# A two-pass graph network with a normalised row stream: degree products in three row groups, and the stream's stores issued by ScalarE

### Which function is being tuned?

```python
deg = segment_sum(ones, dst); has_msg = (deg > 0)[:, None]
for t in range(2):
    m = concatenate([h[src], h[dst]], -1) @ W_msg[t].T + b_msg[t]
    agg = segment_sum(m, dst)
    gi = agg @ W_ih[t].T + b_ih[t]
    gh = h @ W_hh[t].T + b_hh[t]
    r = sigmoid(ir + hr); z = sigmoid(iz + hz)
    n = tanh(inn + r * hn)
    h = where(has_msg, (1 - z) * n + z * h, h)
return layernorm(x + h)          # rows without an edge: layernorm(2 x)
```

### Which lines change?

The three degree products of a step no longer read the same six rows of the array. `degl` and `WB` are held three times, at partitions 0, 32 and 64, and the products for psR, psI and psZ take one copy each. For this `degl` is loaded with three transfers of six rows a step in place of two of three rows, and the bias rows are prepared over 70 partitions in place of 6. The stores of the row stream move from SyncE to ScalarE: the first piece applied in a step is stored behind `tanh` of that step, the others at the start of the next step. SyncE keeps the loads.

```diff
+GROUPS = 3
+BR = (GROUPS - 1) * 32 + 6
-        degl = [sb(f"degl{k}", [6, SLOTS], BF16) for k in range(3)]
+        degl = [sb(f"degl{k}", [GROUPS * 32, SLOTS], BF16) for k in range(3)]
-        WB = [sb(f"WB{t}", [6, 3 * P], BF16) for t in range(2)]
+        WB = [sb(f"WB{t}", [BR, 3 * P], BF16) for t in range(2)]
+        def group(i):
+            return slice(32 * i, 32 * i + 6)
...
-                for r in (1, 2):
-                    sp.dma_start(degl[d][3 * (r - 1):3 * r, :],
-                                 rows_d[r:r + 1, cols(b)].broadcast_to([3, SLOTS])).then_inc(degl_in[d], 16)
+                for i in range(GROUPS):
+                    sp.dma_start(degl[d][32 * i:32 * i + 6, :],
+                                 bass.AP(rows_d.tensor, EP + b * SLOTS, [[EP, 2], [0, 3], [1, SLOTS]]))\
+                      .then_inc(degl_in[d], 16)
...
             def stream(g):
-                loads = [s for s in range(SUBS) if STAT_STEP[s] == g + 1]
-                stores = [s for s in range(SUBS) if APPLY_STEP[s] == g]
-                for n in range(max(len(loads), len(stores))):
-                    for s in loads[n:n + 1]:
-                        ln_load(s)
-                    for s in stores[n:n + 1]:
-                        ln_store(s)
+                for s in range(SUBS):
+                    if STAT_STEP[s] == g + 1:
+                        ln_load(s)
...
-                nc.tensor.matmul(psR[:, :], WB[t][:, r_], degl[d][:, :], start=False, stop=True).then_inc(r_done, 1)
+                nc.tensor.matmul(psR[:, :], WB[t][group(0), r_], degl[d][group(0), :], start=False, stop=True).then_inc(r_done, 1)
...
-                nc.tensor.matmul(psI[:, :], WB[t][:, n_], degl[d][:, :], start=True, stop=False)
+                nc.tensor.matmul(psI[:, :], WB[t][group(1), n_], degl[d][group(1), :], start=True, stop=False)
...
-                nc.tensor.matmul(psZ[:, :], WB[t][:, z_], degl[d][:, :], start=True, stop=False)
+                nc.tensor.matmul(psZ[:, :], WB[t][group(2), z_], degl[d][group(2), :], start=True, stop=False)
...
+            def ln_store(g, first):
+                pieces = [s for s in range(SUBS) if APPLY_STEP[s] == g]
+                for s in pieces[0:1] if first else pieces[1:]:
+                    k = s % LN_RING
+                    act.wait_ge(ln_done, s + 1)
+                    nc.scalar.dma_start(sub_rows(out, s), lnbuf[k][0:sub_p(s)]).then_inc(ln_out[k], 16)
...
             for b in range(NB):
                 if 1 <= b < LAST:
                     evac_h(b + 1)
+                ln_store(b - 1, False)
                 spare(b)
                 ln_apply(b, 0, 4)
                 sigmoid_r(b)
                 search(b)
                 ln_apply(b, 4, 10)
                 tanh(b)
+                ln_store(b, True)
                 ln_apply(b, 10, 14)
...
             for b in range(NB):
                 g = NB + b
                 search(g)
+                ln_store(g - 1, False)
                 ln_apply(g, 0, 4)
                 sigmoid_r(g)
                 if b >= 3:
                     f_apply(b - 3)
                 ln_apply(g, 4, 10)
                 tanh(g)
+                ln_store(g, True)
                 ln_apply(g, 10, None)
```

More of the change, by code:

```diff
@@ L156, in build @@
         wihT = [over_h1(2 * 3 * P).rearrange("p (c g) -> p c g", c=2) for _ in range(2)]
-        bm_rep = [over_h1(2 * 6).rearrange("p (c r) -> p c r", c=2) for _ in range(2)]
+        bm_rep = [over_h1(2 * BR).rearrange("p (c r) -> p c r", c=2) for _ in range(2)]
         bias_f = over_h1(3 * P)
@@ L347, in ln_load @@
                 sp.dma_start(lnbuf[k][0:sub_p(s)], sub_rows(x, s)).then_inc(ln_in[k], 16)
[L349 to L352, removed]
             def spill(b):
@@ L519, in mult_bias @@
                 for c in range(2):
-                    last = nc.tensor.matmul(to[0:6, 0:3 * P], bm_rep[t][:, c, :], wihT[t][:, c, :],
+                    last = nc.tensor.matmul(to[0:BR, 0:3 * P], bm_rep[t][:, c, :], wihT[t][:, c, :],
                                             start=(c == 0), stop=(c == 1))
@@ L585, in gates @@
                 nc.tensor.matmul(psR[:, :], WD[t][:, r_], dhT[v][:, :], start=False, stop=False)
-                pe.wait_ge(degl_in[d], (g // 3 + 1) * 32)
+                pe.wait_ge(degl_in[d], (g // 3 + 1) * 16 * GROUPS)
                 if b == 0:
                     pe.wait_ge(w_ready, t + 1)
-                nc.tensor.matmul(psR[:, :], WB[t][:, r_], degl[d][:, :], start=False, stop=True).then_inc(r_done, 1)
+                nc.tensor.matmul(psR[:, :], WB[t][group(0), r_], degl[d][group(0), :], start=False, stop=True).then_inc(r_done, 1)
                 if g >= 1:
                     pe.wait_ge(npre_done, g)
-                nc.tensor.matmul(psI[:, :], WB[t][:, n_], degl[d][:, :], start=True, stop=False)
+                nc.tensor.matmul(psI[:, :], WB[t][group(1), n_], degl[d][group(1), :], start=True, stop=False)
                 if g >= 1:
                     pe.wait_ge(z_ready, g)
-                nc.tensor.matmul(psZ[:, :], WB[t][:, z_], degl[d][:, :], start=True, stop=False)
+                nc.tensor.matmul(psZ[:, :], WB[t][group(2), z_], degl[d][group(2), :], start=True, stop=False)
                 if g >= 1:
@@ L864, in _ @@
             nc.vector.memset(carry[0:1, 0:1], 0.0)
+            nc.vector.memset(sel[0:BR, :], 0.0)
             for a in (f_src, f_dst, near[:, 1, :]):
@@ L904, in _ @@
                     last = nc.vector.tensor_copy(bm_rep[t][:, c, :],
-                                                 bcol[:, 2 * t + c:2 * t + c + 1].broadcast_to([P, 6]))
+                                                 bcol[:, 2 * t + c:2 * t + c + 1].broadcast_to([P, BR]))
             last.then_inc(bm_ready, 1)
@@ L940, in _ @@
             dve.wait_ge(consts, 2)
-            link(nc.vector.tensor_tensor(sel[0:6, 0:3], ident[0:6, 0:3], ident[0:6, 3:6], ALU.add))
+            for i in range(GROUPS):
+                one = ident[group(i), 32 * i:32 * i + 6]
+                last = nc.vector.tensor_tensor(sel[group(i), 0:3], one[:, 0:3], one[:, 3:6], ALU.add)
+            link(last)
             def gate_bias(t):
@@ L950, in bias_rows @@
                 if t == 1:
-                    take(bias_f[0:6, :], psV[0:6, 0:3 * P], n)
+                    take(bias_f[0:BR, :], psV[0:BR, 0:3 * P], n)
                 dve.wait_ge(w_taken, n)
@@ L954, in bias_rows @@
                 for k in range(3):
-                    link(nc.vector.tensor_copy(part[k][0:6, :], rem[0:6, :]))
+                    link(nc.vector.tensor_copy(part[k][0:BR, :], rem[0:BR, :]))
                     if k < 2:
-                        link(nc.vector.tensor_tensor(rest[k][0:6, :], rem[0:6, :], part[k][0:6, :], ALU.subtract))
+                        link(nc.vector.tensor_tensor(rest[k][0:BR, :], rem[0:BR, :], part[k][0:BR, :], ALU.subtract))
                         rem = rest[k]
[L959 to L965, removed]
+                link(nc.vector.tensor_scalar(pick[0][0:BR, :], part[0][0:BR, :], sel[0:BR, 0:1], None, ALU.mult))
+                link(nc.vector.scalar_tensor_tensor(out=pick[1][0:BR, :], in0=part[1][0:BR, :], scalar=sel[0:BR, 1:2],
+                                                    in1=pick[0][0:BR, :], op0=ALU.mult, op1=ALU.add))
+                return nc.vector.scalar_tensor_tensor(out=WB[t][:, :], in0=part[2][0:BR, :], scalar=sel[0:BR, 2:3],
+                                                      in1=pick[1][0:BR, :], op0=ALU.mult, op1=ALU.add)
+            take(bias_f[0:BR, :], psR[0:BR, 0:3 * P], 3)
             for t in range(2):
```

### What did one profiled run look like?

One profiled execution on the slowest core, in us unless ns is written; L12 is line 12 of the kernel. 1 busy time (PEld: TensorE's weight loads), 2 busy tenths in 40 slices (PEclk: granted clock), 3 DMA queues, 4 the chain that ended last, 5 costly groups with the idle time before them and its releaser, 6 DMA issues.

```text
span 1109.7 us, 15479 instructions
## 1 busy us (share of the span) xinstructions
PE 1037.3 (93%) x3895; PEld 503.4 (45%) x3895; DVE 866.7 (78%) x2172; ACT 763.0 (69%) x1904; POOL 790.9 (71%) x791
## 2 busy tenths in 40 slices
PE   4899999999999999999959899999999999999990
PEld 2444454445454454544424444444544454454440
DVE  4889988888878888788847887777877877878862
ACT  1396887999988999889957765555556555554331
POOL 6777777777777777775027377777777777777775
PEclk9899999999999999999979999999999999999995
DMA  6799899999999999999867544344334434333310
GB/s 208 240 313 362 286 311 340 314 375 347 318 341 320 362 348 337 323 331 349 294 225 226 168 125 114 115 128 120 116 119 122 116 118 126 117 112 100 104 53 30
DMA packets 125229, 246.04 MB, mean 222 GB/s; under 512 B 25742, under 2 KB 62521, under 8 KB 125140
## 3 DMA queue, kind: packets, MB, share of 16 engines
q1 hardware_dynamic: 96820, 193.47, 50.7%
q0 software_dynamic: 25088, 49.87, 15.3%
q10 hardware_dynamic: 3232, 1.72, 0.6%
HBM read 143.64 MB, written 102.88 MB: 222 GB/s over the span
## 4 chain that ended last, share of the span: by engine, by line
PE 50%; ACT 20%; DVE 18%; issue 7%; DMA 3%; POOL 1%; SPq 1%; ACTq 0%; DVEq 0%; POOLq 0%
ACT lnbuf L771 11%; PE psN L598 5%; DVE st L881 4%; PE psI L599 4%; PE psI L600 4%; PE psR L581 4%; PE psR L583 4%; PE psZ L603 4%; PE psR L585 4%; PE psZ L605 4%; PE psZ L604 4%; PE psV L633 2%; PE psS L558 2%; ACT psV L793 2%; PE psH L619 2%
## 5 line engine op out<-in xcount | busy, mean ns | idle before, releaser
L771 ACT ACTIVATE lnbuf<-lnbuf,small 128x128 f32<-128x128 f32 (+1 forms) x784 | 321.7, 488 | 13.8 <-DVE small L1038 13.7
L445 POOL DMA_INDIRECT srcbuf<-h_rows,pos x196 | 193.1, 985 | 113.2 <-DMA h_rows<-rows 53.7
L477 POOL DMA_INDIRECT out_rows<-h,idx x196 | 201.1, 1026 | 75.6 <-issue 52.5
L445 POOL DMA_INDIRECT dstbuf<-in_x,idx x192 | 194.8, 1015 | 58.5 <-issue 57.0
L445 POOL DMA_INDIRECT srcbuf<-in_x,idx x192 | 192.5, 1003 | 60.0 <-issue 57.0
L757 ACT ACTIVATE rn<-rn,bias 128x512 f32<-128x512 f32 x98 | 70.7, 722 | 127.6 <-DVE rn L1001 127.2
L881 DVE BATCH_NORM_STATS2 st<-lnbuf 128x6 f32<-128x256 f32 x392 | 148.1, 419 | 1.9 <-DMA lnbuf<-in_x 1.8
L745 ACT ACTIVATE rn<-psR,bias 128x512 f32<-128x512 f32 x98 | 66.7, 681 | 93.4 <-PE psR L589 78.1
L977 DVE TENSOR_TENSOR_SCAN aT<-same,aT,psS 128x512 f32<-128x512 bf16 x96 | 122.1, 1272 | 1.8 <-PE psS L558 1.8
L752 ACT ACTIVATE zz<-psZ,bias 128x512 f32<-128x512 f32 x98 | 66.5, 679 | 69.1 <-PE psZ L605 69.1
L1015 DVE TENSOR_TENSOR dd<-zz,dd 128x512 f32<-128x512 f32 x98 | 67.4, 688 | 55.0 <-ACT zz L752 54.9
(11 more groups left out here) (189 smaller groups left out, 1827.2 us busy)
## 6 DMA issues: line engine op xcount, KB each, us to landing
lnbuf<-in_x SPq DMA_DIRECT2D x97, 512.0 KB, 7.4
out_rows<-lnbuf SPq DMA_DIRECT2D x97, 512.0 KB, 6.6
same<-rows_d SPq DMA_DIRECT2D x98, 128.0 KB
deg_rep<-deg_d SPq DMA_DIRECT2D x98, 128.0 KB
h_rows<-srcbuf SPq DMA_DIRECT2D x49, 256.0 KB
xd_spill<-dstbuf SPq DMA_DIRECT2D x49, 256.0 KB, 5.2
h_rows<-rows SPq DMA_DIRECT2D x49, 256.0 KB
dstbuf<-xd_spill SPq DMA_DIRECT2D x49, 256.0 KB, 2.7
```

The costliest lines, as they stand in the source:

```text
L445: nc.gpsimd.indirect_dma_start(out=buf[:, tcol(t)], out_offset=None, in_=rows_of, in_offset=bass.IndirectOffsetOnAxis(ap=index(t), axis=0) ...
L477: nc.gpsimd.indirect_dma_start(out=out, out_offset=bass.IndirectOffsetOnAxis(ap=idx[:, 2, c:c + 1], axis=0), in_=h1[:, tcol(c)], in_offset ...
L771: last = nc.scalar.activation(lnbuf[s % LN_RING][0:n, r, :], lnbuf[s % LN_RING][0:n, r, :], ACT.Identity, bias=small[v][0:n, 4, c:c + 1], ...
```

### What were the times without the change?

| | before |
|---|---|
| time, median of 3 runs | 1114.9 us (1113.62 to 1116.94) |
| profiled execution: time, span | 1111.45 us, 1109.7 us |
| busy: PE, DVE, ACT, POOL | 93%, 78%, 69%, 71% |
| first and second pass, psZ L603 from the first to the last start | 38.6 to 563.3 us, 588.6 to 1081.1 us |
| issue of one stream store on SyncE (L352), min/median/max | 337/338/1498 ns |
| issue of one stream load on SyncE (L347), min/median/max | 332/472/2012 ns |
| SyncE waited in all at the stream stores (L352) for ACT | 244.6 us, 78 times |

### What happened to the run time?

The kernel now needs 0.84% more time.

The changed kernel takes 1125.1 us, median of 4 runs (1122.8 to 1126.1), against 1115.5 us of before (now 4 runs). The ratio is 1.0084, with a 95% interval of 1.0061 to 1.0107: slower by 0.8%, well clear of the noise.

The account below looks back on a forecast made before the run. TensorE was taken to set the pace in the first pass, GpSimd's back-to-back transfers from the first scatter on. 1114.9 - 8 (first pass) + 2.5 (later last store) - 1 (shorter waits) gave about 1108.5 us, range 1096 to 1124.

Parts of the forecast that it names:

- TensorE's saving: Three degree products side by side in their row groups: a step of about 10.2 us loses up to 0.45 us.
- GpSimd ends the second pass: Second pass: TensorE's gain is lost, as GpSimd has hardly 2.5 us of slack from the first scatter to the end.
- 1.28 us each, back to back: Second pass: GpSimd starts 78 indirect transfers in 100 us, eight to a step, so the end moves with the first scatter.
- The strongest way to the other side: First pass: store issues cost ScalarE 1.3 us a step, steps grow 0.2 us, about 1126 us; chance of slower 0.26.
- 8 us from the first pass: First pass, some 50 steps: 0.15 us a step expected to remain of TensorE's gain, about 8 us.
- the stores on ScalarE: First pass: nearly two store issues a step, 0.7 to 0.9 us, against ScalarE's slack of about 1.1 us.
- The 2.5 us for the later last store: Before the first scatter: last store issued at about 633.4 us instead of about 630.8, giving back 2.5 us.
- The last 1 us: End of the kernel: the shorter tail of GpSimd's waits gives about 1 us.

### Why was the prediction wrong?

The forecast was about 1108.5 us, faster by 0.6%; the kernel became slower, 1125.1 us against 1115.5 us. The main cause is measured: in the second pass GpSimd's indirect transfers end the kernel, and the faster TensorE step moved them onto VectorE's operations with two SBUF operands, which hold them up. 58 of 356 transfers became long (over 1.15 us, where the plain ones take 0.94 to 1.02 us) where 17 were, GpSimd's busy time from the first scatter on rose from 357.9 to 371.9 us, and the stretch from 468.5 to 480.1 us. With the three products put back into one row group in the second pass alone, everything else left changed, 15 were long, the stretch was 468.5 us again, and the kernel took 1115.1 us. That the two SBUF operands matter is shown too: with one of these operations given a PSUM operand in the second pass, 42 transfers started within it and none was long (the kernel took 1120.4 us, as others of VectorE's operations then met them).

**Right: TensorE's saving.** It was put at up to 0.45 us a step. The three products now start together, and the undisturbed step of the second pass fell from 10.25 to 9.82 us.

**Right, and half of the answer: GpSimd ends the second pass.** The prediction said that the gain would be lost there, as GpSimd goes from transfer to transfer with hardly 2.5 us of slack. It had 2.4 us.

**The step that failed: "1.28 us each, back to back".** These words are of GpSimd's transfers in the second pass, and from them the prediction had the end move with the first scatter alone. It took this pace for fixed, so that a faster TensorE could only be worth nothing there. But the pace held because the transfers hardly met VectorE's operations. The median step of 10.25 us was as long as GpSimd's eight transfers (8 x 1.28 us), so the two kept their places to each other, and the places were good ones. A step of 9.82 us has no room for eight. GpSimd fell behind until it met the operations of VectorE, and there it stayed in step with TensorE in a bad place: from 658 to 835 us it started seven transfers in each step, two of them long. As an estimate from these numbers, 7 x 1.28 us and two delays of some 0.43 us are the 9.82 us of a step. 39 of the long ones lie between 650 and 850 us. After that TensorE had used up its lead and waited for gathers, as the waits of PE from 640 to 1080 us show (us in total, times, longest us); before, there were no waits in this stretch:

```profile
PE psS L555 <- DMA srcbuf<-h_rows,pos: 14.8, 20, 2.1
```

So the gain was not just lost off the critical path; it was turned into a delay on it. The strongest way to the other side named ScalarE as the new limit of the first pass, about 1126 us. The figure is near the measured one, but the way was another.

**Wrong: 8 us from the first pass.** It ended where it had: 524.6 us for 524.2 us. Two things ate the gain. With the same three transfers and stores, but the products in one row group, the pass took 527.0 us, and with three groups 524.1 to 524.6 us in three traces: the row groups gave 2.4 to 2.9 us, not 8. With the stores moved alone it took 524.7 us, so the three transfers and the new layout had cost 2.3 us (one trace of each). The saving is there in most steps, and a few steps take it back. Of the 48 steps those that became shorter sum to -17.6 us, with -0.43 us in most; the others sum to +18.0 us, of which five steps have 14.5 us (+4.3, +3.6, +2.3, +2.2, +2.1). One of the five, in the timeline of PE after:

```profile
276.28 0.39 PE L589 MATMUL psI<-degl,WB 6*128 6x512 bf16 x1
278.91 0.50 PE L592 MATMUL psZ<-degl,WB 6*128 6x512 bf16 x1 [2.25 <-ACT zz L749]
279.35 2.08 PE L595 MATMUL psN<-hT,WH 128*128 128x512 f32 x2
```

and in the windows of after:

```profile
270.00:276.00 6.00, 6.00 (x24) 3.17 (x22) 4.14 (x16) 3.90 (x13) 4.49 (x5) 1.00 1.04 396
276.30:278.90 2.60, 0.36 (x3) 0.06 (x2) 2.31 (x9) 2.60 (x7) 1.99 (x3) 1.00 1.03 372
279.30:282.20 2.90, 2.90 (x5) 1.30 (x5) 2.69 (x10) 2.66 (x8) 2.21 (x3) 0.50 0.82 269
282.50:286.00 3.50, 3.50 (x9) 1.43 (x8) 3.50 (x8) 3.50 (x9) 2.76 (x3) 1.00 0.92 338
```

TensorE ran ahead, then stood for 2.25 us until ScalarE (busy for all 2.60 us of that stretch) had emptied psZ, and behind the wait its granted clock was 0.50, the 1.2 GHz level, so that the same product took 2.08 us where it takes 1.13 us at 1.00. Over the first pass TensorE's wait for `zz` rose from 10.1 to 18.7 us, and windows at 0.50 lie at five places in it where they lay at three. So TensorE looked like the limit (busy 98%), but ScalarE and VectorE stood right behind it. A wait comes ahead of each of these drops, but a wait alone does not bring one. In the kernel that differs only in the second pass the same product waited as long at the same place, and the granted clock stayed at 1.00 (timeline of PE and a window of that kernel):

```profile
277.71 0.38 PE L592 MATMUL psZ<-degl,WB 6*128 6x512 bf16 x1 [2.24 <-ACT zz L749]
278.03 1.13 PE L595 MATMUL psN<-hT,WH 128*128 128x512 f32 x2
...
277.70:281.00 3.30, 3.29 (x8) 1.53 (x9) 3.03 (x12) 3.06 (x8) 2.62 (x3) 1.00 0.69 255
```

Its first pass took 524.1 us all the same, so the clock is not what decided the pass; what brings a drop is left open.

**Mis-sized: the stores on ScalarE.** They were priced at 0.7 to 0.9 us a step. The move alone measured 1.0006 (0.9992 to 1.0021): an issue of 0.34 us runs beside the activation ahead of it. The 2.5 us for the later last store were too much also, as far as single traces tell: from the first gather of the second pass to the first scatter it is 61.3 us, for 60.7 us before, and also 61.3 us with the row groups and the stores left on SyncE. The last 1 us, from a shorter tail of waits, had a ground: GpSimd's 2.4 us of idle time did go. It did not help, as its instructions took 14.0 us more.

**Not priced: the three transfers.** An issue of `degl` grew from 274 to 590 ns, and there are three for two. With the row groups alone and the stores left on SyncE, the first pass took 531.7 us and the kernel 1129.5 us. The move of the stores to ScalarE gives these 7 us back; alone it is worth nothing that can be measured.

### What carries over to other kernels?

Where one engine goes from instruction to instruction without a gap and ends the kernel, its pace is still not a constant: look at how far its own instructions vary, and at what runs beside the long ones. A faster step elsewhere shifts everything beside it, and two engines that go round together can stay in a bad place for many steps, so a saving off the critical path can cost time on it; undoing it in one stage alone shows this within one run. Count the instructions in each step, before and after: eight that became seven said it here. Before counting on a gain in a stage where the engine is 98% busy, look at how much slack the engines behind it have in their heaviest steps, not on average.

### What did the runs show of the hardware?

- An indirect transfer of GpSimd that starts while VectorE runs a `tensor_tensor` with both operands in SBUF (0.67 to 0.72 us for 128x512) waits for its end. In all seven traces the duration of the long ones, 1.15 to 1.55 us, is the rest of that operation plus 0.81 to 0.89 us. One that starts before the operation does takes its plain 0.94 to 1.02 us, and so do most that start in its first 0.04 us. With one operand in PSUM there is no delay: 42 started within `psD<-psD,dd` and took 0.94 to 1.02 us, and so did those within `rn<-rn,psI`. The Trainium skill, SBUF — State Buffer, section "Who interferes with whom", says that a VectorE instruction with two SBUF inputs contends with a GpSimd instruction that reads SBUF, since its second input comes through the shared read interface. The traces agree, here for GpSimd's issues of indirect transfers.
- Three products of six rows in row groups 0, 1 and 2, to three PSUM banks, start within 0.01 us of each other and cost 0.32 us in all up to the next product, where three in one group cost 0.75 us.
- TensorE's granted clock was 0.50 for the products behind a wait of 2.25 us, after it had been 1.00 up to it; in another execution it stayed at 1.00 behind a wait of 2.24 us at the same place.
- An issue of a transfer with a source pattern of 2 x 3 x 512 took SyncE 590 ns in the median, that of a plain broadcast of one row to three 274 ns.
